# Second attention of a gated cross-attention network: the value product as three products of rounded parts

## The chip, the core and the metric

The kernel runs on one core of a Trainium2 chip, in one launch. The metric is the device time of that launch in microseconds, inputs and output in device memory. Its engines are TensorE (matrix products, PE in the rows, its weight loads PEld), VectorE (DVE), ScalarE (ACT), GpSimd (POOL) and SyncE (SP), which issues the DMAs. Each works through its own instructions in order; semaphores tie them together. Products are written to PSUM, in eight banks of 512 float32 elements per partition; TensorE reads its operands from SBUF.

## The reference

Two layers of gated cross-attention with feed-forward networks over 16 sequences of 256 tokens, width 256, all float32. The part that the change touches is the attention of the second layer, one head of width 256:

```python
def _L1_xattn_ref(q_in, k_v, Wq, bq, Wk, bk, Wv, bv):
    SCALE = EMBED ** (-0.5)
    q = q_in @ Wq + bq
    k = k_v @ Wk + bk
    v = k_v @ Wv + bv
    sim = jnp.einsum('bid,bjd->bij', q, k) * SCALE
    attn = jax.nn.softmax(sim, axis=-1)
    return jnp.einsum('bij,bjd->bid', attn, v)

x = x + jnp.tanh(g_xattn[0]) * _L0_xattn_ref(_layernorm(x), ctx_1024, ctx_1024, ...)
x = x + jnp.tanh(g_ffn[0]) * _L0_ffn_ref(_layernorm(x), ...)
x = x + jnp.tanh(g_xattn[1]) * _L1_xattn_ref(_layernorm(x), ctx_1024, ...)
x = x + jnp.tanh(g_ffn[1]) * _L1_ffn_ref(_layernorm(x), ...)
```

## The kernel before

The four lines of the reference are four stages, one after the other; x stays in SBUF (`x_all`) between them. Each stage is a block of five instruction streams, one per engine, and the next block's streams start when all of this one are over.

The second attention is the third stage. It works through the 16 sequences b in software-pipelined steps. Step k of `loop3` does, on each engine, parts of four neighbouring sequences: normalisation of b+3, transposes of the normalised x and of the context of b+2, query projection, value projection, scores and softmax of b+1, transposed probabilities and value product of b, and the residual addition of b-1. Four steps lead in (k = -3 to 0), a hardware loop makes three turns of four steps, and four steps end it. The scores' maximum (`aneg`) is taken 16 times, from the step k = -1 on.

Most products are already made from rounded parts: a float32 operand is split into a rounded part (suffix H, type float32r, written by ScalarE out of PSUM) and the remainder (suffix L, VectorE: PSUM less the H part), and a product is H by H, H by L and L by H. So are the query projection (`rows`, L1179), the value projection and the scores (`by_token`, L1190). The value product (L1232) is not: its operands `apT` (transposed probabilities, copied out of PSUM by ScalarE at L1097) and `av` (v times the gate, ScalarE at L1105) are plain float32, and each of its four matmuls in a step appears in the trace as two records. TensorE's transposes (L1170, L1214) are float32 as well.

The order of a step, engine by engine:
- TensorE: transposes of `mxn` and of the context; query projection; transposes of the probabilities `ap_` of b; value projection of b+1 into the one bank `v_b`; scores of b+1; value product of b into `o_b`.
- ScalarE: `axH`, `acH`, `aqH` (with the bias), `apT` of b, then the two exponentials of b+1 (they wait for `abias`), then `av` of b+1.
- VectorE: statistics of b+3 (L161, L164); the residual of b-1 (L1128, out of `o_b`); the reciprocal of the sums (L1133); `aqL` (L1116); `axL` and `acL` (L1111); the maximum `aneg` (L1143), `anm` and `abias`; `adot` of b+3 (L1157), `au` and `ausc`. In the last steps it also clips the weights of the next stage (L1152).
- GpSimd: the normalisation of b+3 from the statistics, `mxc` and `mxn`, then the addition of a bias row to `x_all` (L183).
- SyncE: loads the context of later sequences.

Semaphores count the results; `nth(n)` adds a fixed credit to a count. TensorE's value projection of b+1 waits until ScalarE has read `v_b` of b (`a_vb`), its transposes of the probabilities until the ones before were read (`a_pTs`), and the scores until both halves of `aqL` are there (`a_qL`).

Of the kernel before, what the change touches and what calls it, by code (L numbers as in the profile page):

```python
# [27 lines left out]
P = 128  # L28
# [14 lines left out]
def flamingo(nc, x, ctx, g_xattn, g_ffn, Wq0, Wk0, Wv0, Wo0, U1, V1, b1, U2, V2, b2,  # L43
# [11 lines left out]
    with ExitStack() as whole:  # L55
# [16 lines left out]
        def counted(name):  # L72
            s = sem(name)
            credits.append(s)
            return s
# [137 lines left out]
        def low_part(eng, i):  # L213
# [32 lines left out]
        a_s, a_max, a_bias, a_exp, a_inv, a_pT, a_pTs, a_o, a_res = (counted(n) for n in (  # L246
            "a_s", "a_max", "a_bias", "a_exp", "a_inv", "a_pT", "a_pTs", "a_o", "a_res"))
        a_row = counted("a_row")
        c_in = [sem("c_in0"), sem("c_in1")]

        t_ones, t_part, t_total, t_mean, t_quant, t_clip, t_turn, t_act, t_dve, t_rnd = (sem(n) for n in (
# [788 lines left out]
        ausc = sb("ausc", [P, 2, TB], F32, p3)  # L1040
        anm = sb("anm", [P, TB], F32, p3)
        adot = sb("adot", [P, TB, D], F32, p3)
        av = sb("av", [P, TB, D], F32, p3)
        aneg = sb("aneg", [P, TB], F32, p3)
        abias = sb("abias", [P, TB], F32, p3)
        asum = sb("asum", [P, TB], F32, p3)
        ainv = sb("ainv", [P, TB], F32, p3)
        ap_ = sb("ap", [P, TB, SEQ], F32, p3)
        apT = sb("apT", [P, TB, SEQ], F32, p3)
        xT_b, cT_b, q_b, v_b, pT_b, o_b = bank[0:6]  # L1050
        s_bank3 = bank[6:8]

# [13 lines left out]
        with nc.Block() as block:  # L1066
# [15 lines left out]
            @block.scalar  # L1082
            def _(act):
                def step(b0, k):
                    b, par = b0 + k, k % 2
                    if inside(b0, k + 2, NB):
                        act.wait_ge(a_xT, nth(b + 3))
                        act.activation(axH[:, par, :, :], halves(xT_b), ACT.Copy).then_inc(a_xTH, 1)
                        act.wait_ge(a_cT, nth(b + 3))
                        act.activation(acH[:, par, :, :], halves(cT_b), ACT.Copy).then_inc(a_cTH, 1)  # L1090
                    if inside(b0, k + 1, NB):
                        act.wait_ge(a_q, nth(b + 2))
                        for m in range(KD):
                            act.activation(aqH[:, m, :], q_b[:, m * SEQ:(m + 1) * SEQ], ACT.Identity, bias=keyT[:, m:m + 1]).then_inc(a_qH, 1)
                    if inside(b0, k, NB):
                        act.wait_ge(a_pT, nth(b + 1))
                        act.activation(apT[:, :, :], halves(pT_b), ACT.Copy).then_inc(a_pTs, 1)  # L1097
                    if inside(b0, k + 1, NB):
                        act.wait_ge(a_bias, nth(b + 2))
                        for t in range(TB):  # L1100
                            act.activation(ap_[:, t, :], s_bank3[1 - par][:, t * SEQ:(t + 1) * SEQ], ACT.Exp, bias=abias[:, t:t + 1],
                                           scale=SCALE, accum_out=asum[:, t:t + 1]).then_inc(a_exp, 1)
                        act.wait_ge(a_v, nth(b + 2))
                        act.wait_ge(a_o, nth(TB * (b + 1)))
                        act.activation(av[:, :, :], halves(v_b), ACT.Identity, scale=gates[:, 1:2]).then_inc(a_vb, 1)  # L1105
                loop3(act, step)

            @block.vector
            def _(dve):
# [9 lines left out]
                def step(b0, k):  # L1119
# [13 lines left out]
                        dve.reciprocal(ainv[:, :], asum[:, :]).then_inc(a_inv, 1)  # L1133
                    if inside(b0, k + 1, NB):
                        low_biased(KD * (b + 1), a_qH, aqL, q_b, keyT, aqH, a_qL)
                    if inside(b0, k + 2, NB):
                        dve.wait_ge(a_xTH, nth(b + 3))
                        low(axL[:, par, :, :], halves(xT_b), axH[:, par, :, :], a_xTL)
                        dve.wait_ge(a_cTH, nth(b + 3))
                        low(acL[:, par, :, :], halves(cT_b), acH[:, par, :, :], a_cTL)  # L1140
# [12 lines left out]
                    if inside(b0, k + 3, NB):  # L1153
# [6 lines left out]
                        dve.tensor_scalar(au[:, 1 - par, :], au[:, 1 - par, :], rowC[:, 0:1], None, ALU.add).then_inc(a_row, 1)  # L1160
                        dve.wait_ge(a_row, nth(2 * (b + 3) + 1))
                        dve.tensor_scalar(ausc[:, 1 - par, :], au[:, 1 - par, :], SCALE, None, ALU.mult).then_inc(a_row, 1)
                loop3(dve, step)

            @block.tensor
            def _(pe):
# [28 lines left out]
                def step(b0, k):  # L1195
# [12 lines left out]
                        rows(q_b, (wqkH, wqkL), axH[:, nxt, :, :], axL[:, nxt, :, :], a_q)  # L1208
                    if inside(b0, k, NB):
                        pe.wait_ge(a_exp, nth(TB * (b + 1)))  # L1210
                        pe.wait_ge(a_pTs, nth(b))
                        for j in range(TB):
                            for t in range(TB):
                                i = pe.transpose(pT_b[:, j * SEQ + t * P:j * SEQ + (t + 1) * P], ap_[:, t, j * P:(j + 1) * P], ident[:, :])  # L1214
                        i.then_inc(a_pT, 1)
                    if inside(b0, k + 1, NB):
                        pe.wait_ge(a_cTL, nth(b + 2))
                        pe.wait_ge(a_vb, nth(b + 1))
                        if isinstance(b0, int) and b0 + k == -1:
                            pe.wait_ge(w_low, len(splits) - 1)  # L1220
                        by_token(v_b, acH[:, nxt, :, :], acL[:, nxt, :, :], wv3H, wv3L, a_v)
# [2 lines left out]
                        pe.wait_ge(a_exp, nth(TB * b))  # L1224
                        by_token(s_bank3[nxt], aqH, aqL, acH[:, nxt, :, :], acL[:, nxt, :, :], a_s)
                    if inside(b0, k, NB):
                        pe.wait_ge(a_pTs, nth(b + 1))
                        pe.wait_ge(a_vb, nth(b + 1))
                        pe.wait_ge(a_res, nth(TB * b))
                        for t in range(TB):  # L1230
                            for j in range(TB):
                                i = pe.matmul(o_b[:, t * D:(t + 1) * D], apT[:, j, t * P:(t + 1) * P], av[:, j, :],  # L1232
                                              start=(j == 0), stop=(j == TB - 1))
                            i.then_inc(a_o, 1)
                loop3(pe, step)
        p3.close()
# [263 lines left out]
```

## Time and profile before

| | us |
|---|---|
| median of 3 runs | 939.62 |
| lowest, highest | 938.69, 939.63 |
| the profiled execution, its device time | 941.95 |
| its span in the trace, first to last instruction | 940.1 |
| TensorE busy | 874.9 (93%) |
| VectorE busy | 615.8 (66%) |
| ScalarE busy | 657.8 (70%) |
| GpSimd busy | 485.5 (52%) |
| mean granted TensorE clock | 0.983 |

All times are microseconds from the start of the span. A timeline row has a start, a duration, the engine, the line of the kernel, the operation, output and inputs by the program's names, and in brackets the idle time ahead of it with what ended it ("issue" is time in which the engine waited for nothing that the profile shows). Matmuls are pipelined: a record lasts longer than the distance to the next, so for TensorE's pace one reads starts, not durations; the same holds in part for VectorE and ScalarE, whose next instruction may start 0.1 us ahead of the last one's end.

### The profile page before, as it was taken

How to read it: one execution, taken by the hardware profiler on the slowest of the kernel's cores; microseconds unless marked ns; L12 is line 12 of the kernel's file. 1: busy time of each engine (PE TensorE's matmuls, PEld its weight loads, DVE VectorE, ACT ScalarE, POOL GpSimd, SP SyncE). 2: the span in 40 equal slices, each digit the busy share in tenths (PEclk: the TensorE clock that was granted, in tenths of full speed). 3: DMA queues.
4: the chain of work that ended last, by engine and by line, in shares of the span. 5: the costliest groups of instructions: out<-in, count | busy, mean ns of one | idle time of the engine just before them, and what ended most of it. 6: DMA issues, size and time to landing. Idle time of an engine off the chain costs nothing. (4 is left out here: it accounts for less than half of the span.)

```text
span 940.1 us, 23167 instructions
## 1 busy us (share of the span) xinstructions
PE 874.9 (93%) x6914; PEld 718.0 (76%) x6914; DVE 615.8 (66%) x2230; ACT 657.8 (70%) x1816; POOL 485.5 (52%) x989
## 2 busy tenths in 40 slices
PE   4899999999999999999999699996999996899996
PEld 3689988898898998998998555453899994566664
DVE  2466666666666666666666645544788875999994
ACT  3677777777778787777777455553455553898996
POOL 2655355535553555455544413364555534788883
PEclk9899999999999999999999989999999998999999
DMA  7200000000000000040000000000111100011001
GB/s 199 76 24 2 23 22 22 0 22 22 22 0 22 22 22 0 22 156 0 0 1 2 24 0 1 0 1 12 34 35 33 33 12 1 1 35 36 25 33 57
DMA packets 26547, 24.88 MB, mean 26 GB/s; under 512 B 5248, under 2 KB 25856, under 8 KB 26496
## 3 DMA queue, kind: packets, MB, share of 16 engines
q1 hardware_dynamic: 26208, 24.26, 8.6%
q8 instruction: 24, 0.39, 0.2%
q14 instruction: 27, 0.22, 0.1%
q10 hardware_dynamic: 288, 0.00, 0.0%
HBM read 20.06 MB, written 4.19 MB: 26 GB/s over the span
## 5 line engine op out<-in xcount | busy, mean ns | idle before, releaser
L391 POOL TENSOR_SCALAR probs<-probs,rowinv 128x128 f32<-128x128 f32 x256 | 95.2, 372 | 165.1 <-DVE rowinv L561 163.7
L466 ACT ACTIVATE probs<-probs,negmax 128x256 f32<-128x256 f32 x256 | 127.3, 497 | 0.0
L392 POOL TENSOR_SCALAR probs<-probs,rowinv 128x256 f32<-128x256 f32 x256 | 122.4, 478 | 0.0
L707 PE MATMUL banks<-ident,probs 128*128 128x128 f32 x768 | 107.9, 276 | 1.9 <-POOL probs L392 1.9
L561 DVE RECIPROCAL rowinv<-rowsum 128x4 f32<-128x4 f32 x128 | 22.5, 176 | 129.9 <-ACT probs L466 129.9
L555 DVE CUSTOM_DVE_ANT_0 probs<-banks,mask 128x256 f32<-128x256 f32 x256 | 107.5, 420 | 0.0
L694 PE MATMUL banks<-k_sb,q_sb 64*128 64x256 f32 (+1 forms) x1024 | 102.2, 340 | 3.3 <-ACT q_sb L457 2.6
L464 ACT ACTIVATE probs<-probs,negmax 128x128 f32<-128x128 f32 x256 | 100.3, 392 | 0.8 <-DVE negmax L555 0.8
L694 PEld LDWEIGHTS banks<-k_sb,q_sb 64*128 64x128 f32 x1024 | 86.2, 188 | 18.2 <-issue 11.6
L721 PE MATMUL banks<-probsT,v_sb 128*64 128x256 f32 (+1 forms) x1024 | 97.3, 332 | 1.3 <-DVE probsT L565 1.3
L707 PEld LDWEIGHTS banks<-ident,probs 128*128 128x128 f32 x768 | 86.6, 142 | 5.6 <-POOL probs L392 3.0
L553 DVE CUSTOM_DVE_ANT_0 probs<-banks,mask 128x128 f32<-128x128 f32 x256 | 73.3, 286 | 25.7 <-PE banks L694 24.9
L721 PEld LDWEIGHTS banks<-probsT,v_sb 128*64 128x64 f32 x1024 | 63.6, 136 | 28.4 <-DVE probsT L565 1.7
L736 PE MATMUL banks<-WoH,oH 128*128 128x256 f32 x256 | 77.8, 304 | 4.4 <-DVE oL L535 4.4
L676 PE MATMUL banks<-xTH,WqH 128*128 128x256 f32 x256 | 78.4, 306 | 0.5 <-ACT v_sb L451 0.5
L565 DVE COPY probsT<-banks 128x384 f32<-128x384 f32 x128 | 70.9, 554 | 10.0 <-PE banks L707 9.5
L471 ACT ACTIVATE probsT<-banks 128x384 f32<-128x384 f32 x128 | 61.6, 481 | 22.1 <-PE banks L707 20.0
L676 PE MATMUL banks<-xTH,WqL 128*128 128x256 f32 x256 | 72.8, 284 | 0.0
L676 PE MATMUL banks<-xTL,WqH 128*128 128x256 f32 x256 | 72.8, 284 | 0.0
L736 PE MATMUL banks<-WoH,oL 128*128 128x256 f32 x256 | 72.4, 283 | 0.0
L736 PE MATMUL banks<-WoL,oH 128*128 128x256 f32 x256 | 72.3, 282 | 0.0
L896 ACT ACTIVATE fh<-banks,b1T 128x512 f32<-128x512 f32 x64 | 41.2, 684 | 28.0 <-PE banks L950 27.9
(241 smaller groups left out, 2445.5 us busy)
## 6 DMA issues: line engine op xcount, KB each, us to landing
x_all<-in_x_dram SPq DMA_DIRECT2D x16, 256.0 KB, 2.8
ctx_sb<-in_ctx_dram SPq DMA_DIRECT2D x16, 256.0 KB, 3.0
ctx<-in_ctx_dram SPq DMA_DIRECT2D x16, 256.0 KB, 2.7
out_dram<-x_all SPq DMA_DIRECT2D x16, 256.0 KB, 2.1
raw<-in_L_xattn_W_q_dram SPq DMA_DIRECT2D x1, 1024.0 KB, 8.0
raw<-in_L_xattn_W_o_dram SPq DMA_DIRECT2D x1, 1024.0 KB, 11.4
raw<-in_L_ffn_w_gate_dram SPq DMA_DIRECT2D x1, 1024.0 KB, 7.4
raw<-in_L_ffn_w_up_dram SPq DMA_DIRECT2D x1, 1024.0 KB, 10.1
```

The source lines that it names most:

```text
L391: pool.tensor_scalar(probs[:, r, 0:P], probs[:, r, 0:P], rowinv[:, r, 0:1], 1.0, ALU.mult, ALU.mult)
L392: pool.tensor_scalar(probs[:, r, P:BLK], probs[:, r, P:BLK], rowinv[:, r, 1:2], 1.0, ALU.mult, ALU.mult).then_inc(norm_done, 1)
L464: act.activation(probs[:, r, 0:P], probs[:, r, 0:P], ACT.Exp, bias=negmax[:, r, 0:1], scale=-1.0, accum_out=rowsum[:, r, 0:1])
L466: act.activation(probs[:, r, P:BLK], probs[:, r, P:BLK], ACT.Exp, bias=negmax[:, r, 1:2], scale=-1.0, accum_out=rowsum[:, r, 1:2]).then_in ...
L553: dve.tensor_tensor_reduce(probs[:, r, 0:P], first, mask[:, P:2 * P], -1.0, -MASKED * 10, ALU.add, ALU.min, negmax[:, r, 0:1])
L555: dve.tensor_tensor_reduce(probs[:, r, P:BLK], second, mask[:, :], -1.0, -MASKED * 10, ALU.add, ALU.min, negmax[:, r, 1:2]).then_inc(max_d ...
L565: dve.tensor_copy(probsT[:, pr, 0, :], pT_bank[0][:, 0:BLK]).then_inc(pT_even, 1)
L676: i = pe.matmul(prep_bank[:, pr * SEQ:(pr + 1) * SEQ], w[:, k, cols], c[:, par, k, :], start=(n == 0), stop=(n == 3 * KD - 1))
L694: i = pe.matmul(s_at[(pr, h)][t], q_sb[rows, pr, t * P:(t + 1) * P], k_sb[rows, par, 0:(t + 1) * P], start=True, stop=True)
L707: i = pe.transpose(pT_bank[h][:, n * P:(n + 1) * P], probs[:, r, c:c + P], ident[:, :])
L721: i = pe.matmul(o_bank[h * DK:(h + 1) * DK, pr * SEQ + t * P:(pr + 1) * SEQ], v_sb[:, par, t * DK:(t + 1) * DK], probsT[:, pr, h, t * SEQ: ...
L736: i = pe.matmul(wo_bank[:, t * D:(t + 1) * D], o[:, pr, t * P:(t + 1) * P], w[:, 2 * j + pr, :], start=(j == 0 and n == 0), stop=(j == QB ...
```

## The change

The transposed probabilities and v are kept as rounded part and remainder. ScalarE's two evacuations write the rounded parts `apTH` and `avH` in place of `apT` and `av`. VectorE makes the remainders: `apTL` with a tensor_tensor (transposed probabilities in PSUM less `apTH`), right behind `aqL`, and `avL` with one scalar_tensor_tensor (v in PSUM times the gate, less `avH`), at the end of the step. Both have 512 elements per partition. TensorE makes twelve matmuls of rounded type for each sequence in place of four of float32. Two new semaphores, `a_pTl` and `a_vl`, take the place of `a_pTs` and `a_vb` in TensorE's waits: the bank of the transposed probabilities, the bank of v and the value product now wait for VectorE where they waited for ScalarE.

```diff
-        av = sb("av", [P, TB, D], F32, p3)
+        avH, avL = (sb(n, [P, TB, D], F32R, p3) for n in ("avH", "avL"))
-        apT = sb("apT", [P, TB, SEQ], F32, p3)
+        apTH, apTL = (sb(n, [P, TB, SEQ], F32R, p3) for n in ("apTH", "apTL"))
 ...
 @block.scalar
                         act.wait_ge(a_pT, nth(b + 1))
-                        act.activation(apT[:, :, :], halves(pT_b), ACT.Copy).then_inc(a_pTs, 1)
+                        act.activation(apTH[:, :, :], halves(pT_b), ACT.Copy).then_inc(a_pTs, 1)
 ...
                         act.wait_ge(a_o, nth(TB * (b + 1)))
-                        act.activation(av[:, :, :], halves(v_b), ACT.Identity, scale=gates[:, 1:2]).then_inc(a_vb, 1)
+                        act.activation(avH[:, :, :], halves(v_b), ACT.Identity, scale=gates[:, 1:2]).then_inc(a_vb, 1)
 ...
 @block.vector
                     if inside(b0, k + 1, NB):
                         low_biased(KD * (b + 1), a_qH, aqL, q_b, keyT, aqH, a_qL)
+                    if inside(b0, k, NB):
+                        dve.wait_ge(a_pTs, nth(b + 1))
+                        low(apTL[:, :, :], halves(pT_b), apTH[:, :, :], a_pTl)
 ...
                         dve.tensor_scalar(ausc[:, 1 - par, :], au[:, 1 - par, :], SCALE, None, ALU.mult).then_inc(a_row, 1)
+                    if inside(b0, k + 1, NB):
+                        dve.wait_ge(a_vb, nth(b + 2))
+                        dve.scalar_tensor_tensor(out=avL[:, :, :], in0=halves(v_b), scalar=gates[:, 1:2], in1=avH[:, :, :].bitcast(F32),
+                                                 op0=ALU.mult, op1=ALU.subtract).then_inc(a_vl, 1)
 ...
 @block.tensor
                         pe.wait_ge(a_exp, nth(TB * (b + 1)))
-                        pe.wait_ge(a_pTs, nth(b))
+                        pe.wait_ge(a_pTl, nth(b))
 ...
                         pe.wait_ge(a_cTL, nth(b + 2))
-                        pe.wait_ge(a_vb, nth(b + 1))
+                        pe.wait_ge(a_vl, nth(b + 1))
 ...
-                        pe.wait_ge(a_pTs, nth(b + 1))
-                        pe.wait_ge(a_vb, nth(b + 1))
+                        pe.wait_ge(a_pTl, nth(b + 1))
+                        pe.wait_ge(a_vl, nth(b + 1))
                         pe.wait_ge(a_res, nth(TB * b))
                         for t in range(TB):
+                            n = 0
                             for j in range(TB):
-                                i = pe.matmul(o_b[:, t * D:(t + 1) * D], apT[:, j, t * P:(t + 1) * P], av[:, j, :],
-                                              start=(j == 0), stop=(j == TB - 1))
+                                for p, v in ((apTH, avH), (apTH, avL), (apTL, avH)):
+                                    i = pe.matmul(o_b[:, t * D:(t + 1) * D], p[:, j, t * P:(t + 1) * P], v[:, j, :],
+                                                  start=(n == 0), stop=(n == 3 * TB - 1))
+                                    n += 1
                             i.then_inc(a_o, 1)
```

In the built program, VectorE's instructions of a step inside the hardware loop, from the reciprocal to the maximum of the scores, stand like this before (sizes are partitions by elements, and the line is that of the respective file):

```order
L1133 RECIPROCAL ainv<-asum 128x2
L1115 REGISTER_ALU
L1116 SCALAR_TENSOR_TENSOR aqL<-banks,keyT,aqH 128x256 x2
L1111 TENSOR_TENSOR axL<-banks,axH 128x512
L1111 TENSOR_TENSOR acL<-banks,acH 128x512
L1143 TENSOR_REDUCE aneg<-banks 128x2
```

and like this after:

```order
L1134 RECIPROCAL ainv<-asum 128x2
L1116 REGISTER_ALU
L1117 SCALAR_TENSOR_TENSOR aqL<-banks,keyT,aqH 128x256 x2
L1112 TENSOR_TENSOR apTL<-banks,apTH 128x512
L1112 TENSOR_TENSOR axL<-banks,axH 128x512
L1112 TENSOR_TENSOR acL<-banks,acH 128x512
L1147 TENSOR_REDUCE aneg<-banks 128x2
```

`apTL` stands between `aqL` and `axL`. At the end of a step and the beginning of the next, VectorE has before:

```order
L1160 TENSOR_SCALAR au<-au,rowC 128x2
L1161 REGISTER_ALU
L1162 TENSOR_SCALAR ausc<-au 128x2
L161 ISA
L161 BN_STATS mst<-x_all 128x6
```

and after:

```order
L1164 TENSOR_SCALAR au<-au,rowC 128x2
L1165 REGISTER_ALU
L1166 TENSOR_SCALAR ausc<-au 128x2
L1169 SCALAR_TENSOR_TENSOR avL<-banks,gates,avH 128x512
L161 ISA
L161 BN_STATS mst<-x_all 128x6
```

`avL`, with its wait for ScalarE's `avH`, stands ahead of the statistics of the next step. On TensorE, the end of the scores, the value product and the next step's transposes are before:

```order
L1190 MATMUL banks<-acL,aqH 128x256
L1190 MATMUL banks<-acH,aqL 128x256
L1232 MATMUL banks<-av,apT 128x256 x4
L1199 REGISTER_ALU
L1170 MATMUL banks<-ident,mxn 128x128 x4
```

and from the same place after, the first six of the twelve matmuls:

```order
L1198 MATMUL banks<-acL,aqH 128x256
L1198 MATMUL banks<-acH,aqL 128x256
L1242 MATMUL banks<-avH,apTH 128x256
L1242 MATMUL banks<-avL,apTH 128x256
L1242 MATMUL banks<-avH,apTL 128x256
L1242 MATMUL banks<-avH,apTH 128x256
L1242 MATMUL banks<-avL,apTH 128x256
L1242 MATMUL banks<-avH,apTL 128x256
```

Four matmuls of float32 become twelve of the rounded type; nothing else moves on TensorE.

## Rows read from the trace of the kernel before

**Rows 1.** The page, part 1: engines' busy us, share of the span, instructions
```profile
PE 874.9 (93%) x6914; PEld 718.0 (76%) x6914; DVE 615.8 (66%) x2230; ACT 657.8 (70%) x1816; POOL 485.5 (52%) x989
```

**Rows 2.** Busy time by stretch; last: granted TensorE clock, DMA share, GB/s
```profile
640.00:654.00 14.00, 9.36 (x46) 4.47 (x44) 6.21 (x20) 5.42 (x9) 4.77 (x7) 1.00 0.04 9
654.00:664.00 10.00, 7.22 (x40) 7.01 (x41) 5.40 (x15) 3.32 (x5) 7.30 (x9) 0.66 0.13 40
664.00:784.00 120.00, 116.56 (x850) 108.23 (x848) 92.59 (x293) 59.57 (x154) 54.95 (x66) 1.00 0.09 27
```

**Rows 3.** VectorE's timeline, starts of `aneg`; columns: start us, us, engine, line
```profile
671.90 0.69 DVE L1143 TENSOR_REDUCE aneg<-banks 128x2 f32<-128x512 f32 x1 [0.60 <-PE banks L1190]
...
763.80 0.69 DVE L1143 TENSOR_REDUCE aneg<-banks 128x2 f32<-128x512 f32 x1 [0.58 <-PE banks L1190]
...
771.38 0.69 DVE L1143 TENSOR_REDUCE aneg<-banks 128x2 f32<-128x512 f32 x1 [0.60 <-PE banks L1190]
...
778.06 0.69 DVE L1143 TENSOR_REDUCE aneg<-banks 128x2 f32<-128x512 f32 x1 [1.78 <-PE banks L1190]
```

**Rows 4.** Timeline of VectorE, a plain step and what follows a loop turn
```profile
725.48 0.69 DVE L1143 TENSOR_REDUCE aneg<-banks 128x2 f32<-128x512 f32 x1 [0.60 <-PE banks L1190]
...
727.72 0.17 DVE L1162 TENSOR_SCALAR ausc<-au 128x2 f32<-128x2 f32 x1
727.84 0.75 DVE L161 BATCH_NORM_STATS2 mst<-x_all 128x6 f32 x2
...
729.92 0.17 DVE L1133 RECIPROCAL ainv<-asum 128x2 f32<-128x2 f32 x1
730.39 0.88 DVE L1116 SCALAR_TENSOR_TENSOR aqL<-banks,keyT,aqH 128x256 fp32r<-128x256 f32 x2 [0.30 <-ACT aqH L1094]
731.18 0.68 DVE L1111 TENSOR_TENSOR axL<-banks,axH 128x512 fp32r<-128x512 f32 x1
731.78 0.68 DVE L1111 TENSOR_TENSOR acL<-banks,acH 128x512 fp32r<-128x512 f32 x1
733.06 0.69 DVE L1143 TENSOR_REDUCE aneg<-banks 128x2 f32<-128x512 f32 x1 [0.60 <-PE banks L1190]
...
734.22 0.43 DVE L1157 SCALAR_TENSOR_TENSOR adot<-mxn,rowW 128x256 f32<-128x256 f32 x1
...
735.96 0.75 DVE L161 BATCH_NORM_STATS2 mst<-x_all 128x6 f32 x2 [0.49 <-issue]
...
737.24 0.88 DVE L1128 SCALAR_TENSOR_TENSOR x_all<-banks,ainv,x_all 128x256 f32 x2 [0.20 <-issue]
```

**Rows 5.** Timeline of TensorE around the value product of the same step
```profile
723.74 0.39 PE L1190 MATMUL banks<-acH,aqH 128*128 128x256 f32 x1
...
725.28 1.89 PE L1232 MATMUL banks<-av,apT 128*128 128x256 f32 x8
727.00 0.60 PE L1170 MATMUL banks<-ident,mxn 128*128 128x128 f32 x4
...
729.67 0.36 PE L1190 MATMUL banks<-wv3H,acH 128*128 128x256 f32 x1
```

**Rows 6.** Timeline of VectorE, end of the stage before
```profile
649.11 1.41 DVE L852 SCALAR_TENSOR_TENSOR x_all<-banks,gates,x_all 128x512 f32<-128x512 f32 x2 [1.13 <-PE banks L973]
```

**Rows 7.** Timeline of ScalarE, evacuation of v in the plain step
```profile
727.57 0.69 ACT L1105 ACTIVATE av<-banks,gates 128x512 f32<-128x512 f32 x1
```

**Rows 8.** Timeline of the last value product and the last residual
```profile
781.67 1.99 PE L1232 MATMUL banks<-av,apT 128*128 128x256 f32 x8 [0.69 <-ACT apT L1097]
...
783.75 0.88 DVE L1128 SCALAR_TENSOR_TENSOR x_all<-banks,ainv,x_all 128x256 f32<-128x256 f32 x2 [2.17 <-PE banks L1232]
```

**Rows 9.** Timelines of GpSimd and VectorE, lead-in; of GpSimd, plain step
```profile
656.50 1.26 POOL L183 TENSOR_TENSOR x_all<-x_all,gbv 128x512 f32<-128x512 f32 x1
...
656.57 1.47 DVE L1157 SCALAR_TENSOR_TENSOR adot<-mxn,rowW 128x256 f32<-128x256 f32 x1 [2.27 <-POOL mxn L180]
...
732.43 1.27 POOL L183 TENSOR_TENSOR x_all<-x_all,gbv 128x512 f32 x1
```

More of the change, by code:

```diff
@@ L248, in flamingo @@
         a_row = counted("a_row")
+        a_pTl, a_vl = counted("a_pTl"), counted("a_vl")
         c_in = [sem("c_in0"), sem("c_in1")]
```

## Prediction

> **What bounds the kernel now.** First the page: TensorE is busy for 93% of the span, VectorE for 66% [rows 1]. These are means over four stages, so the stage that is changed has to be read by itself. It is the second attention, about 665 to 785 us. By stretches, TensorE is busy there for 116.6 of 120 us at a granted clock of 1.00, but VectorE for 92.6 of 120 us, far more than its mean [rows 2]. The change takes work from the first engine and gives work to the second, so the question is how much room VectorE has.
>
> For that I took one operation that stands once in every step, the maximum of the scores (`aneg`), and read its starts. From 671.90 to 763.80 us there are 12 intervals, 91.90 us, so 7.66 each [rows 3]; a plain one is 7.58 (725.48 to 733.06), one in which the hardware loop turns over is longer. Inside a plain step [rows 4], VectorE works without a gap except for 0.60 us ahead of `aneg`, where it waits for TensorE's score products, and 0.30 us ahead of `aqL`, where it waits for ScalarE's `aqH`, which in turn waits for TensorE. So VectorE's slack is 0.9 us in 7.58. TensorE's idle time in the whole stretch is 3.4 of 120 us [rows 2]. TensorE is the bound today, with VectorE close behind.
>
> **What the change takes from TensorE.** The eight records of the value product in a step take 727.00 - 725.28 = 1.72 us from start to start, 0.215 each [rows 5]. The products of rounded parts come every 0.12 us: from the first score product (723.74) to the value product (725.28) are 12 of them in 1.54 us, with a longer first one, so about 0.12 each in a stream [rows 5]. Twelve of them in place of eight records are 1.44 us. TensorE gains 0.28 us a step, 16 steps 4.5 us, if it stays the bound. That is the whole possible gain.
>
> **What it gives to VectorE.** `apTL` has the form of `axL` (512 elements, PSUM and SBUF in, rounded type out): 0.68 us, and the next starts after 0.60 (731.18 to 731.78) [rows 4]. `avL` is a scalar_tensor_tensor of 512 elements, which the attention does not have yet. Nearest from above is the one of the stage before with PSUM and SBUF in: two take 1.41 us, so 0.67 from start to start and 0.74 for one [rows 6]; from below `axL`'s 0.60. I take 0.67, since the operation is the same. Together 1.27 us a step against 0.9 of slack: 7.58 - 0.9 + 1.27 = 7.95 if VectorE never waited. So the added work does not fit even when its place is ideal.
>
> Its place is not ideal, because of **one added wait**. `avL` needs `avH`, which ScalarE makes after both exponentials, and these follow `abias`. In the step of before, `av` starts 727.57 - 725.48 = 2.09 us after `aneg` and lasts 0.69 [rows 7]: it ends at +2.78 and `avL` can start at +2.81. VectorE is done with `ausc` at 727.89, +2.41 [rows 4]. It stands for 0.40 us, and behind it in its queue are the statistics, the residual, the reciprocal and `aqL`, on which TensorE's score products wait. I follow the step from `aneg` at 0:
> - `avL` +2.81, next operation +3.48. Before, the statistics started at +2.36: 1.12 later.
> - From the statistics to the earliest start of `aqL` are 2.25 us (727.84 to 729.92 + 0.17) [rows 4]: `aqL` at +5.73. `aqH` has long been there, since the front of TensorE's step comes 0.28 earlier than now.
> - From `aqL` to the next `aneg` are 2.67 us (730.39 to 733.06), through the score products [rows 4]: +8.40.
> - VectorE by itself: `aqL` 0.79, `apTL` 0.60, `axL` 0.60, `acL` 0.68: also +8.40.
>
> So a step is 8.40 us, 0.82 more than a plain one, and TensorE then stands for some 1.4 us in each ahead of the score products.
>
> What I cost at nothing, and its cover: the value projection now waits for `avL` (its bank is read later). It starts 729.67 - 725.48 = +4.19 today, +3.91 after the gain, `avL` ends at +3.55: 0.35 us of cover [rows 5]; were it gone, the delay would still fall into TensorE's 1.4 us of idle time. The value product waits for `apTL` (+7.2) and starts after the scores (+8.2): 1 us. The transposes wait for the `apTL` of the step before, just as long gone. GpSimd's normalisation starts from the statistics and moves with them; its result is used a period later.
>
> **Loop turns and ends.** Where the loop turns, VectorE today has 0.49 us of idle "issue" ahead of the statistics and 0.20 ahead of the residual [rows 4], partly hidden behind TensorE. With VectorE the bound both count: 0.69 at two turns, and 0.36 at the loop's entry, where I take the half. Twelve intervals: 12 x 8.40 + 1.38 + 0.36 = 102.5 against 91.9: **+10.6**. The interval ahead of 671.90 has no residual yet, which makes room for `avL`, so I cost it at nothing; a plain step's 0.8 us is its upper bound. 763.80 to 771.38 has no statistics behind it, so `aqL` comes at about +4.7 where a plain step has it at +4.91, **-0.2**. 771.38 to 778.06 was short (6.68) since most is gone there [rows 3]; VectorE now has `avL` to +3.48, residual 0.88, reciprocal 0.17 and some 0.1 between them, so `aqL` +4.7 and 2.67 behind it: 7.4, **+0.7**. Then the end: today the last value product starts 781.67, 3.61 after `aneg`, and the residual at 783.75, 2.08 later [rows 8]. Now `avL`, residual and reciprocal stand ahead of `apTL`: +4.63, done +5.31, residual at 5.35 + 2.08 - 0.28 = +7.15 against +5.69: **+1.45**. The next stage starts only when this one is over, so all of it reaches the end. The sum is 10.6 - 0.2 + 0.7 + 1.45 = +12.6 us. The profiled span of 940.1 us becomes 952.7; on the median of the runs, 939.62, it is **952.2**.
>
> **A shared port, weighed.** In the lead-in, one `adot` (both inputs in SBUF) that started 0.07 us after a GpSimd addition lasted 1.47 us and ended 0.28 after it, where the one of the plain step takes 0.43 [rows 4, 9]. In a plain step that addition ends at 733.70 and `adot` starts at 734.22. Its end is 5.86 us after the statistics' start (727.84), that is 732.43 + 1.27 [rows 9], so in the new step at +3.48 + 5.86 = +9.34, and the next `adot` at +8.40 + 1.16 = +9.56. Clear by 0.2 us. The Trainium skill (SBUF — State Buffer, "Who interferes with whom") says that a VectorE instruction with two SBUF inputs contends with a GpSimd one that reads SBUF and that the later one blocks wholly, while one with at most one SBUF input does not contend. By that rule the row above is such a case, and the two added operations, with one input in PSUM, bring no new one: the sum stays. What could come is the old pair meeting, a rival below.
>
> **Rivals.**
> 1. *The wait is hidden, VectorE's work alone sets the step.* 8.00 instead of 8.40 (the chain above less 0.40; the sum by slack gave 7.95) in twelve intervals, and 0.4 less twice at the end: 5.6 less, **946.6**. For it: my `avL` start rests on ScalarE rows that another order could advance. Against: the exponentials' chain from `abias` is plain in the rows. Chance 0.12.
> 2. *Faster: TensorE stays the bound.* Place: the steady step. Then the 4.5 us are gained: **935.1**. It needs `aqL` at +4.91 - 0.28 = +4.63, and without `avL` the earliest is +4.61: `avL` and its wait would have to cost nothing where I count 1.12. Up to 0.30 of them a step stays as long as it is now, and that is the point from which the change turns slower. Chance 0.03, and 0.02 for a result within 0.2%.
> 3. *`adot` meets the GpSimd addition each step.* `adot` 1.47 in place of 0.43, of which 0.40 vanish in the wait for `avH`: 0.6 a step, 14 steps, 9 us: **961**. A longer step parts the pair again. Chance 0.06.
> 4. *TensorE's clock falls from 2.4 to 1.2 GHz with 1.4 us of idle in each step.* It does fall in this trace: 654 to 664 us, with 7.2 of 10 us busy, shows a mean of 0.66 [rows 2]. But 640 to 654 us, with 9.4 of 14 us busy, was still granted 1.00 [rows 2], and the new step is busy for some 7.0 of 8.4. If it fell for the scores behind the idle time: 12 products at 0.24 in place of 0.12, 1.4 us a step, 15 steps: **973**. Chance 0.05.
>
> My forecast has the remaining 0.72. The range takes in the first rival, and 4 us above for a longer `avL` (0.1 us each is 1.6), 0.05 more behind `aqL` (0.6), the first interval (0.8) and more loss at the turns: 946.4 to 956.5. Differences of 0.2%, 1.9 us, are about what can be told. Slower: 0.95, same 0.02, faster 0.03.
>
> **What would show it.** Right: starts of `aneg` 8.4 us apart; VectorE waiting some 0.4 us ahead of `avL` on ScalarE's `avH`, and almost nowhere else; TensorE idle ahead of the score products, on `aqL`, 1.4 us a step; the value product 1.4 us. Wrong: `avL` far from 0.74 us; a wait of the value projection for `avL`; a clock below 1.00 between 665 and 798 us; `adot` above 0.5 us.

## The result, and the profile after

| | before | after |
|---|---|---|
| median, us | 939.15 (4 runs) | 951.38 (4 runs) |
| lowest to highest | 937.35 to 939.63 | 951.12 to 956.03 |
| ratio, 95% interval | | 1.0144 (1.0121 to 1.0166) |
| span of the profiled execution | 940.1 | 949.3 |

The change makes the kernel slower, by 12.2 us in the medians; 952.2 was forecast. The changed kernel timed again later, beside other kernels (e5 below), gave 952.64 us and a ratio of 1.0135 (1.0120 to 1.0149).

Whole times scatter by some 5 us between runs of one kernel, and the granted clock with them: the run of 956.03 us has a mean of 0.979, the other three 0.984 to 0.986. The earlier stages are granted 1.2 GHz for more of one run than of another. The two profiles show it: from 500 to 600 us the granted clock is 0.95 before and 0.98 after, and the third stage, the first one that the change touches, takes its first `aneg` at 664.71 us before and at 660.25 us after. So the stage itself is best read from `aneg` to `aneg`. Starts from the timelines, and the ends of the last residual and of the span:

| us | before | after | forecast difference | difference |
|---|---|---|---|---|
| first `aneg` | 664.71 | 660.25 | 0 | -4.46 |
| first to second | 7.19 | 7.20 | 0 | 0.0 |
| twelve intervals | 91.90 | 102.57 | +10.6 | +10.67 |
| the next one | 7.58 | 7.27 | -0.2 | -0.3 |
| the last one | 6.68 | 7.19 | +0.7 | +0.5 |
| last `aneg` to the end of the last residual | 6.57 | 9.16 | +1.45 | +2.6 |
| from there to the end of the span | 155.47 | 155.66 | 0 | +0.2 |

The stage costs 13.5 us more where 12.6 was forecast, and this pair of profiles shows 9.2 because the earlier stages happened to be 4.5 us shorter in the second.

The page's first part and the busy time by stretch for the changed kernel (columns as in [rows 1] and [rows 2]):

```profile
PE 869.1 (92%) x6978; PEld 716.8 (76%) x6978; DVE 637.6 (67%) x2262; ACT 657.2 (69%) x1816; POOL 485.3 (51%) x989
```

```profile
664.00:784.00 120.00, 104.66 (x854) 101.17 (x855) 106.21 (x303) 54.18 (x142) 54.58 (x65) 1.00 0.08 25
```

The page hides it again: one per cent for either engine. In the stage TensorE's busy time fell from 116.6 of 120 us [rows 2] to 104.7 and VectorE's rose from 92.6 to 106.2. The bound has changed hands. VectorE's timeline of a plain step after, the counterpart of [rows 4]:

```profile
727.93 0.69 DVE L1147 TENSOR_REDUCE aneg<-banks 128x2 f32<-128x512 f32 x1
...
730.17 0.17 DVE L1166 TENSOR_SCALAR ausc<-au 128x2 f32<-128x2 f32 x1
730.75 0.75 DVE L1169 SCALAR_TENSOR_TENSOR avL<-banks,gates,avH 128x512 fp32r<-128x512 f32 x1 [0.40 <-ACT avH L1106]
731.42 0.74 DVE L161 BATCH_NORM_STATS2 mst<-x_all 128x6 f32 x2
...
733.49 0.17 DVE L1134 RECIPROCAL ainv<-asum 128x2 f32<-128x2 f32 x1
733.60 0.88 DVE L1117 SCALAR_TENSOR_TENSOR aqL<-banks,keyT,aqH 128x256 fp32r<-128x256 f32 x2
734.39 0.68 DVE L1112 TENSOR_TENSOR apTL<-banks,apTH 128x512 fp32r<-128x512 f32 x1
734.99 0.68 DVE L1112 TENSOR_TENSOR axL<-banks,axH 128x512 fp32r<-128x512 f32 x1
735.58 0.68 DVE L1112 TENSOR_TENSOR acL<-banks,acH 128x512 fp32r<-128x512 f32 x1
736.25 0.69 DVE L1147 TENSOR_REDUCE aneg<-banks 128x2 f32<-128x512 f32 x1
```

Only one wait is left, 0.40 us ahead of `avL`, on ScalarE's `avH`. `avL` lasts 0.75 us and holds its place for 0.67, `apTL` for 0.60. `aqL` starts at +5.67 and the step is 8.32 us. TensorE in the same step, the counterpart of [rows 5]:

```profile
734.53 0.39 PE L1198 MATMUL banks<-acH,aqH 128*128 128x256 f32 x1 [1.03 <-DVE aqL L1117]
...
736.05 0.29 PE L1242 MATMUL banks<-avH,apTH 128*128 128x256 f32 x1
...
737.48 0.60 PE L1178 MATMUL banks<-ident,mxn 128*128 128x128 f32 x4
```

The value product takes 1.43 us from start to start (1.72 before) and TensorE stands for 1.03 us ahead of the scores. The gain is there and is swallowed by the wait. The list of waits of 664 to 800 us says the same in sums (four of its lines):

```profile
PE banks L1198 <- DVE aqL L1117: 14.2, 12, 1.6
...
DVE avL L1169 <- ACT avH L1106: 7.4, 15, 1.1
...
PE banks L1242 <- DVE apTL L1112: 2.3, 1, 2.3
PE banks L1198 <- DVE avL L1169: 1.8, 3, 0.8
```

The columns are us in total, times, longest. TensorE's wait for `aqL` has a mean of 1.18 us and lies between 0.96 and 1.55. The last line is the value projection, which stood for `avL` three times: 0.80 us ahead of the second `aneg`, 0.54 us in the first of the twelve intervals and 0.46 us in the last interval; in no plain step.

Two things were not forecast. First, the interval at the loop's entry is 9.65 us. The timelines of VectorE and GpSimd there, and in a later step:

```profile
668.25 1.22 DVE L1150 TENSOR_TENSOR anm<-aneg,au 128x2 f32<-128x2 f32 x1
...
737.04 0.24 DVE L1150 TENSOR_TENSOR anm<-aneg,au 128x2 f32<-128x2 f32 x1
```

```profile
668.16 1.28 POOL L183 TENSOR_TENSOR x_all<-x_all,gbv 128x512 f32<-128x512 f32 x1
...
735.99 1.28 POOL L183 TENSOR_TENSOR x_all<-x_all,gbv 128x512 f32 x1
```

`anm` subtracts two elements from two and takes 0.16 us elsewhere. At 668.25 it starts 0.09 us into GpSimd's addition and ends 0.03 us after it; at 737.04 it meets the addition's last 0.23 us. In five of the twelve intervals `anm` is stretched in this way, to 0.24 to 0.30 us, besides the 1.22. In the kernel before it is 0.16 us in all 16 steps, in the plain step 0.15 us behind the addition's end (733.70, [rows 9]):

```profile
733.85 0.16 DVE L1146 TENSOR_TENSOR anm<-aneg,au 128x2 f32<-128x2 f32 x1
```

Second, the end of the stage, TensorE and VectorE after and the busy time there (counterpart of [rows 8]):

```profile
789.74 0.58 PE L1242 MATMUL banks<-avH,apTH 128*128 128x256 f32 x1 [2.35 <-DVE apTL L1112]
790.12 0.41 PE L1242 MATMUL banks<-avL,apTH 128*128 128x256 f32 x1
790.33 0.42 PE L1242 MATMUL banks<-avH,apTL 128*128 128x256 f32 x1
...
792.25 0.41 PE L1242 MATMUL banks<-avH,apTL 128*128 128x256 f32 x1
```

```profile
784.00:789.60 5.60, 2.52 (x20) 2.07 (x18) 3.82 (x10) 2.19 (x6) 0.00 (x0) 0.99 0.00 0
789.60:793.00 3.40, 2.93 (x12) 2.64 (x12) 0.92 (x3) 0.00 (x0) 0.00 (x0) 0.51 0.00 0
```

The last value product starts at +5.26 after `aneg`, where +5.35 was forecast, but its matmuls come every 0.21 us: the granted clock is 0.51 in that stretch, the level of 1.2 GHz.

### The profile page after: what moved, and what is told of

Read it like the earlier page. It is cut to its first block and busy times, and to the rows that moved or that the text cites. A ratio compares the mean times of both kernels' runs of the same rounds, so it can differ in the third digit from the quotient of the medians.

```text
span 949.3 us, 23329 instructions
## 1 busy us (share of the span) xinstructions
PE 869.1 (92%) x6978; PEld 716.8 (76%) x6978; DVE 637.6 (67%) x2262; ACT 657.2 (69%) x1816; POOL 485.3 (51%) x989
## 5 line engine op out<-in xcount | busy, mean ns | idle before, releaser
L1102 ACT ACTIVATE ap<-banks,abias 128x256 f32<-128x256 f32 x32 | 14.9, 470 | 69.8 <-DVE abias L1152 69.8
## 6 DMA issues: line engine op xcount, KB each, us to landing
raw<-in_L_xattn_W_o_dram SPq DMA_DIRECT2D x1, 1024.0 KB, 10.6
```

## The experiments

Each table entry "twelve" is the sum of the same twelve intervals of `aneg`, and "end" runs from the last `aneg` to the end of the last residual, both from the run's profile.

| run | twelve | end | median | ratio (95%) |
|---|---|---|---|---|
| before | 91.90 | 6.57 | | |
| after | 102.57 | 9.16 | 951.38 | 1.0144 (1.0121 to 1.0166) |
| e5, after again | 102.57 | 9.17 | 952.64 | 1.0135 (1.0120 to 1.0149) |
| e1, no `apTL` | 102.25 | 6.80 | 952.05 | 1.0144 (1.0108 to 1.0179) |
| e2, no `avL` | 89.10 | 6.51 | 937.04 | 0.9966 (0.9947 to 0.9985) |
| e3, `avL` behind the statistics | 93.95 | 7.92 | 947.84 | 1.0092 (1.0066 to 1.0119) |
| e4, float32 product | 102.53 | 10.02 | 957.17 | 1.0183 (1.0154 to 1.0211) |
| e6, bias addition behind `adot` | 107.33 | 7.92 | 959.73 | 1.0206 (1.0192 to 1.0219) |
| e9, bias addition behind `ausc` | 100.90 | 8.29 | 953.14 | 1.0144 (1.0117 to 1.0170) |
| e7, e3 and residual moved | 100.22 | 8.02 | 950.10 | 1.0107 (1.0085 to 1.0129) |
| e8, before and residual moved | 97.35 | 7.37 | 946.78 | 1.0078 (1.0061 to 1.0094) |
| e10, e7 and additions behind `ausc` | 90.36 | 8.18 | 938.93 | 0.9993 (0.9977 to 1.0009) |
| e11, after and filler at the end | 102.53 | 7.93 | 951.99 | 1.0131 (1.0103 to 1.0159) |
| e12, e10 and filler | 90.30 | 7.71 | 939.14 | 0.9998 (0.9987 to 1.0010) |

My theory was that the step is set by a chain: `aneg`, `abias`, the exponentials, `avH`, `avL`, the statistics and residual, `aqL`, the score products. The rival was the plain amount of VectorE's work.

**e1: the changed kernel without `apTL`.** TensorE waits for ScalarE's `apTH` in its place.

```diff
-                        dve.wait_ge(a_pTs, nth(b + 1))
-                        low(apTL[:, :, :], halves(pT_b), apTH[:, :, :], a_pTl)
-                                for p, v in ((apTH, avH), (apTH, avL), (apTL, avH)):
+                                for p, v in ((apTH, avH), (apTH, avL)):
```

> The changed kernel without apTL: VectorE makes avL alone, the value product has two terms (H by H, H by L), 8 matmuls a step. The third term is left out of the result. Theory 1 (the chain): the step is set by aneg, abias, the exponentials, avH, avL, the residual, aqL and the score products; apTL stands behind aqL and is not on it. A plain step stays at 8.3 us, the whole comes to 949 to 951.5 us, since only the end of the stage, where apTL is on the path, gets 0.7 us shorter. Theory 2 (the amount): VectorE's sum of work sets the step; 0.60 us a step go, 7.7 us a plain step, 942.5 to 944.5 us.

The twelve intervals are 102.25 us against 102.57: 0.60 us of work a step gone, and nothing gained. The time turns up as a wait of `aneg` on TensorE's scores, as the timeline of e1 shows:

```profile
730.59 0.75 DVE L1166 SCALAR_TENSOR_TENSOR avL<-banks,gates,avH 128x512 fp32r<-128x512 f32 x1 [0.40 <-ACT avH L1106]
...
736.10 0.69 DVE L1144 TENSOR_REDUCE aneg<-banks 128x2 f32<-128x512 f32 x1 [0.59 <-PE banks L1195]
```

The chain it is. The whole, 952.05 us, lies 0.5 above the range that I gave: the end is 2.4 us shorter, but the next stage was 2.4 us longer in that profile (158.04 us for 155.66), with 1.2 GHz at its start.

**e2: the changed kernel without `avL`.**

```diff
-                        dve.wait_ge(a_vb, nth(b + 2))
-                        dve.scalar_tensor_tensor(out=avL[:, :, :], in0=halves(v_b), scalar=gates[:, 1:2], ...).then_inc(a_vl, 1)
-                        pe.wait_ge(a_vl, nth(b + 1))
+                        pe.wait_ge(a_vb, nth(b + 1))
-                                for p, v in ((apTH, avH), (apTH, avL), (apTL, avH)):
+                                for p, v in ((apTH, avH), (apTL, avH)):
```

> The changed kernel without avL and its wait: VectorE makes apTL alone, the value product has two terms (H by H, L by H), TensorE waits for ScalarE's avH. The third term is left out of the result. Theory 1 (the chain): the wait for avH and 0.67 us of avL, 1.1 us together, leave the chain: a plain step of 7.2 to 7.3 us, whole 936 to 938.5 us, below the kernel before. Theory 2 (the amount): only the 0.67 us go, 7.6 to 7.7 us a step, 941 to 943 us.

937.04 us and plain steps of 7.16 to 7.30 us, as theory 1 had it. `avL` with its wait, and with the stalls that its lateness brings (below), costs 13.5 us in twelve intervals, 1.12 each; the prediction had worked out 1.12 without stalls. Held against e9 (below), which has no stalls, it is 11.8 us, 0.98 each. `apTL` alone fits.

**e3: `avL` behind the statistics of the next step**, same work.

```diff
                         batch_stats(dve, b + 3)
+                    if inside(b0, k, NB):
+                        dve.wait_ge(a_vb, nth(b + 1))
+                        dve.scalar_tensor_tensor(out=avL[:, :, :], ...).then_inc(a_vl, 1)
```

> The changed kernel with the same work, but avL one place later on VectorE: behind the statistics of the next step, so that avH is long there. Theory 1: the 0.40 us of wait leave the chain, a plain step of 7.9 to 8.0 us, whole 945.5 to 947.5 us, and no idle time ahead of avL; the value projection starts 0.3 us later on TensorE, inside its idle time. Rival (what costs is the work, wherever it stands, or the value projection now waits too long for avL): 8.3 us a step, 950.5 to 952 us.

Plain steps are 7.66 to 7.74 us, shorter than expected; the twelve are 93.95. VectorE's timeline in e3:

```profile
724.58 0.17 DVE L1170 TENSOR_SCALAR ausc<-au 128x2 f32<-128x2 f32 x1
724.70 0.75 DVE L161 BATCH_NORM_STATS2 mst<-x_all 128x6 f32 x2
725.52 0.25 DVE L164 BATCH_NORM_AGGREGATE mmv<-mst 128x2 f32<-128x6 f32 x2
725.69 0.72 DVE L1126 SCALAR_TENSOR_TENSOR avL<-banks,gates,avH 128x512 fp32r<-128x512 f32 x1
726.32 0.87 DVE L1133 SCALAR_TENSOR_TENSOR x_all<-banks,ainv,x_all 128x256 f32 x2
```

The wait is gone, which is 0.40 of the 0.6 us. The rest is `avL` starting 0.17 us behind the aggregation's start, where the residual used to start 0.28 to 0.45 behind it, and holding its place for 0.63 us. So moving one instruction gives back 8.6 of the 10.7 us. Some 1.7 of the 8.6 are the stretched `anm` (below): it is 0.16 us in every step of e3, and the interval of 9.65 is 7.95. The median, 947.84, is 0.3 us above the range that I gave and 3.5 us below that of after, less than the 8.6: its six runs lie from 943.84 to 950.29, and in the profiled one the next stage was 2.4 us longer than after's.

**e4: all of VectorE's work, but the float32 product.**

```diff
-        avH, avL = (sb(n, [P, TB, D], F32R, p3) for n in ("avH", "avL"))
+        avH, avL = sb("avH", [P, TB, D], F32, p3), sb("avL", [P, TB, D], F32R, p3)
-                                for p, v in ((apTH, avH), (apTH, avL), (apTL, avH)):
+                                for p, v in ((apTH, avH),):
```

and `apTH` in float32 likewise.

> The changed kernel with VectorE's and ScalarE's work and all its waits, but the value product of before: four float32 matmuls a step out of what ScalarE writes (in float32), the remainders computed and unused. Theory 1: TensorE has idle time in every step, so its gain of 0.28 us a step is not on the path: a plain step of 8.3 us as in the changed kernel, whole 951 to 953 us. Rival (TensorE's gain does count and the loss without it would be larger): 4.5 us more, 955 to 957 us.

In the steps theory 1 holds: 102.53 us, as after. In the whole time it missed: 957.17 us lie just above the rival's range of 955 to 957. The profile has the difference elsewhere: 0.3 in the interval behind the twelve, 0.9 at the end (10.02 for 9.16), 2.6 in the next stage (158.24 us), and 1.7 ahead of the stage. At the end of the stage TensorE's pace does count, and it ran there at 1.2 GHz. The 1.7 us ahead of the stage lie ahead of all that was edited; how much of the 2.6 us in the next stage is due to the float32 product is not shown.

**e5 and e6: the changed kernel again, and with GpSimd's bias addition held until `adot` is done.**

```diff
+                pool.wait_ge(a_u, nth(TB * (b + 1)))
             pool.tensor_tensor(x_b, x_b, gbv[:, :].unsqueeze(1).to_broadcast([P, TB, D]),
                                ALU.add).then_inc(m_bias, 1)
```

> The changed kernel unchanged, on the same chip and in the same rounds as the next three, so that they can be compared with it: 951 to 953 us, ratio to the kernel before 1.0144.

> The changed kernel, but GpSimd's addition of the bias row waits until VectorE's adot of the same sequence is done, so that no VectorE operation with two SBUF inputs (anm, adot) runs beside it in the third stage. Theory 1 (the trace of the changed kernel: anm of 1.22 us at 668.25 and of 0.24 us at 737.04, both beside that addition): these delays go; anm 0.16 us everywhere, the interval of 9.65 us becomes 8.6, those of 8.5 become 8.3, together 1.5 to 2.5 us less: 949 to 950 us. Rival (the long anm has another cause, as the first turn of the loop): intervals as in the changed kernel, no change.

e5 repeats the twelve intervals to the hundredth. e6 missed: 107.33 us and steps of 8.8 to 8.9. `anm` is 0.16 us everywhere now, as expected, but the next small operation is hit, in every step (VectorE and GpSimd of e6):

```profile
735.78 1.22 DVE L1169 TENSOR_SCALAR ausc<-au 128x2 f32<-128x2 f32 x1
```

```profile
735.68 1.29 POOL L186 TENSOR_TENSOR x_all<-x_all,gbv 128x512 f32 x1 [2.65 <-DVE adot L1164]
```

`ausc` multiplies two elements by a constant, with one input, in 0.17 us. It starts 0.10 us into the addition and ends 0.03 us after it. My theory that two inputs in SBUF are needed was wrong.

**e9: the addition held until `ausc` is done.**

```diff
+                        pool.wait_ge(a_row, nth(2 * (b0 + k + 4)))
+                        add_bias(pool, b0 + k + 3)
```

> The changed kernel, but GpSimd's bias addition waits until VectorE's ausc of the same sequence is done, not adot as in e6. Theory (a VectorE operation that reads and writes SBUF stands still while GpSimd's addition of 1.27 us runs: anm with two inputs, and, as e6 showed, also ausc with one input of two elements): anm 0.16 and ausc 0.17 us in every step, the interval of 9.65 us becomes 8.5 to 8.7, those of 8.5 become 8.3: twelve intervals of 100.5 to 101.3 us against 102.6, whole 949.5 to 951.5 us. Rival (the addition hurts wherever it stands, or what e6 lost came from its wait): 8.8 us a step as in e6, 958 us.

`anm` and `ausc` are 0.16 and 0.17 us throughout, the interval of 9.65 is 8.59, and the twelve are 100.90: 1.67 us less than after, and 6.4 less than e6 for the same wait two instructions later. The stall is real, and its price in the change is 1.7 us. The whole missed its range of 949.5 to 951.5: the medians (953.14, and 952.64 for e5) don't show the gain, and in e9's profile the next stage took 157.68 us, 2.0 more than after's.

**e7, e8: the residual taken from VectorE.** ScalarE scales, GpSimd adds, and only the last sequence's residual stays on VectorE; e7 on top of e3, e8 on the kernel before. In e7, e10 and e12 a constant of the next stage is also counted on another semaphore (`t_ones` for `t_rnd`), which frees one.

```diff
+                        for t in range(TB):
+                            act.activation(ares[:, t, :], o_b[:, t * D:(t + 1) * D], ACT.Identity, scale=ainv[:, 1 - par, t:t + 1]).then_inc(a_ao, 1)
+                        pool.wait_ge(a_u, nth(TB * (min(b + 4, NB) if isinstance(b, int) else b + 4)))
+                        pool.tensor_tensor(x_b, x_b, ares[:, :, :], ALU.add).then_inc(a_res, 1)
```

> Order as in e3 (avL behind the statistics), and the residual is taken from VectorE: ScalarE scales the output by the reciprocal of the sums into SBUF (two activations of 256 elements, in its idle time behind the transposed probabilities), GpSimd adds it to x (one addition of 512 elements, after adot); only the last sequence stays on VectorE. If VectorE's work is what costs the change its gain: VectorE has 6.8 us a step, TensorE is the bound again with its 0.28 us gained: a plain step of 7.25 to 7.35 us, twelve intervals of 88 to 89.5 us, whole 936 to 938.5 us, since the end of the stage stays longer by 2 us than before. Rival (TensorE gains nothing from three products even as the bound, or a new wait for ScalarE or GpSimd appears): 7.5 us or more, 939 us or more.

> The kernel before with the residual moved in the same way and nothing else. If TensorE is the bound there already, only the 0.1 to 0.2 us a step in which it waits for aqL and part of the loop's turn can go: a plain step of 7.4 to 7.5 us, twelve intervals of 89.5 to 90.5 us, whole 937.5 to 938.5 us. Rival (VectorE was the true bound of the kernel before too): under 7.2 us a step, under 935.5 us.

Both missed: 100.22 and 97.35 us. I had released GpSimd behind `adot` here too. e8 shows what it does to the kernel before, whose plain step went from 7.58 to 8.2 us although VectorE has 0.98 us less to do:

```profile
733.74 1.17 DVE L1164 TENSOR_TENSOR anm<-aneg,au 128x2 f32<-128x2 f32 x1
...
736.20 1.28 DVE L1180 TENSOR_SCALAR ausc<-au 128x2 f32<-128x2 f32 x1
```

Two stalls of about 1.0 and 1.1 us stand against the 0.98 saved.

**e10: as e7, with both additions behind `ausc`** (the bias addition as in e9).

```diff
-                        pool.wait_ge(a_u, nth(TB * (min(b + 4, NB) if isinstance(b, int) else b + 4)))
+                        pool.wait_ge(a_row, nth(2 * (min(b + 4, NB) if isinstance(b, int) else b + 4)))
```

> As e7 (avL behind the statistics, residual scaled by ScalarE and added by GpSimd), but both additions of GpSimd stand behind ausc, where e7 had anm and ausc beside them. Theory: without these collisions VectorE has 6.8 us a step and TensorE is the bound; its step is 7.3 us, or 7.5 where the value projection waits for avL: twelve intervals of 88.5 to 91 us against 91.9 before, whole 937 to 940.5 us. Rival (the move of the residual costs by itself): 8.3 us a step as in e7, 950 us.

The twelve are 90.36 us, 1.5 below the kernel before; plain steps are 7.30 to 7.59. TensorE is nearly the bound again, 87.0 of 90 us busy in the stretch of 672 to 762 us, where after has 76.7 and the kernel before, from 671 to 761 us, 89.0. The busy time of e10 and, from its list of waits in that stretch, TensorE's wait for `avL`:

```profile
672.00:762.00 90.00, 86.97 (x719) 84.31 (x718) 79.28 (x241) 55.92 (x144) 63.30 (x71) 1.00 0.11 33
```

```profile
PE banks L1224 <- DVE avL L1152: 2.8, 8, 0.7
```

So the three products do pay in a step once VectorE is out of the way, but only 1.5 us of the possible 3.4 (twelve times 0.28): the value projection now waits for `avL`, 2.8 us in eight steps. The end of the stage takes the 1.5 us back (8.18 for 6.57). The ratio is 0.9993 (0.9977 to 1.0009), no difference.

**e11, e12: twenty idle products where TensorE waits for the last `apTL`**, on top of after and of e10.

```diff
+                    if isinstance(b0, int) and b0 + k == NB - 1:
+                        for i in range(20):
+                            pe.matmul(q_b[:, 0:SEQ], wqkH[:, 0, 0:P], axH[:, par, 0, :], start=True, stop=True)
```

> The changed kernel with 20 idle products on TensorE (into the bank of the query projection, which nobody reads any more) where it waits for the last apTL, 2.35 us in the trace of the changed kernel. Theory (the last value product runs at 1.2 GHz because TensorE stood still ahead of it): the clock stays at 1.00 until the next stage, the last twelve matmuls come every 0.12 us in place of 0.21, and from the last aneg to the end of the last residual are 7.9 to 8.1 us in place of 9.16. The whole 1 to 2 us less than the changed kernel's 951.4 to 952.6 us, which the runs can hardly tell. Rival (the clock falls for another reason): 0.21 us apart again, 9.2 us.

> e10 with the same 20 idle products at the end of the stage. Twelve intervals of 90.4 us as in e10; from the last aneg to the last residual 6.9 to 7.2 us in place of 8.18, and the next stage 155.5 to 156.5 us. Theory (clock): 936.5 to 938.5 us, a little below the kernel before. Rival: as e10, 938.9 us.

In e11 the last matmuls come every 0.12 us and the end is 7.93 us for 9.16:

```profile
790.02 2.63 PE L1236 MATMUL banks<-axH,wqkH 128*128 128x256 f32 x20
792.62 0.39 PE L1245 MATMUL banks<-avH,apTH 128*128 128x256 f32 x1
792.84 0.28 PE L1245 MATMUL banks<-avL,apTH 128*128 128x256 f32 x1
792.96 0.28 PE L1245 MATMUL banks<-avH,apTL 128*128 128x256 f32 x1
```

So 1.2 us of the end are the pace of the last twelve matmuls at 1.2 GHz. That TensorE's idle time brings the lower clock is made likely by e11, not settled. The same two idle times, 0.87 and 2.34 or 2.35 us, stand without filler in e3, e6 and e9, and in all three the last value product started at full pace, 0.12 us apart. TensorE in e3 and in e6, and e6 by stretch from there:

```profile
781.25 0.39 PE L1242 MATMUL banks<-avH,apTH 128*128 128x256 f32 x1 [2.35 <-DVE apTL L1112]
...
782.66 0.29 PE L1242 MATMUL banks<-avH,apTL 128*128 128x256 f32 x1
```

```profile
798.33 0.39 PE L1245 MATMUL banks<-avH,apTH 128*128 128x256 f32 x1 [2.34 <-DVE apTL L1115]
...
799.74 0.28 PE L1245 MATMUL banks<-avH,apTL 128*128 128x256 f32 x1
```

```profile
800.00:806.00 6.00, 2.86 (x49) 2.70 (x48) 4.54 (x12) 4.22 (x5) 2.33 (x8) 1.00 0.00 0
```

In e6 the clock stays at 1.00 to 806 us, and end and next stage are 7.92 and 155.51 us, as in e11 (7.93 and 155.62) without e11's filler. In e3 and e9 it falls behind the product's start: their ends are short (7.92 and 8.29 us), but the next stage takes 158.09 and 157.68 us where after's takes 155.66. End and next stage together are 166.0 us in both, 164.8 in after, 163.4 in e6 and 163.6 in e11. This is why the whole times of e3 and e9 show less than their steps do. With this idle time and no filler the clock fell in four profiles (after, e5, e3, e9) and held in one (e6); with the filler it held in both (e11, e12).

e12 gains 0.5 us at the end, not the 1.0 to 1.3 expected. Its whole time missed too: 939.14 us is above the 936.5 to 938.5 of the theory, close to the rival's 938.9 and no different from before. No version tried beats the kernel before, except e2, which leaves out a term of the product.

## Why the prediction was right, and where it was not

- **The bound changes hands.** Right: VectorE's slack of 0.9 us against 1.27 us of new work; TensorE's gain of 0.28 us a step was measured (1.43 for 1.72 us), and e4 shows that it is not on the path in the steps.
- **`avL` and the added wait.** Right in place and nearly in size: 0.40 us of wait (forecast 0.40), 0.75 us for one (0.74), 1.12 us a step by e2 with the stalls in it and 0.98 without. `apTL` fitted beside the scores, as the tie of the two sums at +8.40 says: e1 takes it out and nothing moves.
- **The step.** Forecast 8.40 us, measured 8.25 to 8.33 where nothing stalls. The sum of twelve, 10.6 forecast and 10.67 measured, is right partly by luck: without the stalls e9 has 100.90 us, 1.6 below my 102.5, and the stalls bring 1.7. Two terms were too large: the step, and the loop's turns, where I counted 0.69 us each and e9's two intervals are 8.60 and 8.58 us, some 0.3 above its plain ones. TensorE's idle time ahead of the scores was forecast at 1.4 us and has a mean of 1.18.
- **The shared port, weighed.** This step failed, at a price of 1.7 us. I followed `adot` alone, found it "clear by 0.2 us" and gave the meeting a small chance. `adot` never met the addition in the steps of the loop; `anm`, which also has two SBUF inputs, stands ahead of it, at +0.80 where the addition ends at about +1.0, and was stalled. The prediction's own numbers give it, with the +0.79 at which `anm` starts in the kernel before: the addition ends at +9.34, and the next `anm` would start at 8.40 + 0.79 = +9.19. The Trainium skill (SBUF — State Buffer, "Who interferes with whom") counts tensor_scalar in a two-port mode among the operations that contend, beside those with two SBUF inputs. I had quoted only the two SBUF inputs. The traces agree with both: `anm` stood still for 1.06 us, and in e6 `ausc`, a tensor_scalar of two elements, for 1.05 us.
- **The first rival** (the wait hidden) was priced at 8.00 us a step and 5.6 us in all. e3 made it true: 7.7 us, 8.6 us in twelve intervals, 1.7 of them stalls. The residual's start behind the aggregation was a second small loss that I had not separated.
- **The last interval**: +0.7 forecast, +0.5 measured (my terms add up to `aqL` at +4.63, not +4.7, which makes it +0.6), the one before -0.2 and -0.3.
- **The end of the stage**: the term was mis-sized, +1.45 for +2.6. The start of the last value product was right to 0.1 us; that TensorE would run it at 1.2 GHz was not foreseen, which is 1.2 us by e11. I had put the clock's rival only into the steps, where the 0.96 to 1.55 us of idle time never lowered it (granted 1.00 from 664 to 784 us).
- **The signs of being wrong**: two of those that I named came. The value projection waited for `avL` three times, 1.8 us in all, in no plain step and to no measured cost: the first interval is 7.20 us for 7.19, and the scores of the other two started only behind `aqL`. And the clock was below 1.00 ahead of 798 us, at the end of the stage.

## What to carry to other kernels

An engine's slack in a step has to be held against the new work and against the place of each new wait: here one instruction with a wait, at the wrong one of two neighbouring places in VectorE's queue, cost 8.6 of 10.7 us, 1.7 of them because its delay pushed a small operation of VectorE's under one of GpSimd's. A faster product on an engine that then waits is worth nothing until the work that makes its operands has been moved off the engine behind it. When GpSimd works on SBUF in a loop, line up its long operations with VectorE's PSUM work, and look at every small SBUF operation beside them, not only the large ones.

## What was not expected of the hardware

- A VectorE operation of two elements, 0.16 or 0.17 us long, lasts until GpSimd's addition of 1.28 us ends: `anm` with two SBUF inputs (1.22 us) and `ausc`, a tensor_scalar with one (1.22 us). Operations with an input in PSUM beside such an addition kept their length (`acL` 0.68 us at 735.58, beside the addition from 735.99).
- GpSimd's multiplication of 1.04 us (`mxn`) does the same: in e10 it met `anm` with its last part, and `anm` was stretched to 0.30 to 0.39 us in nine steps.
- The same idle time of TensorE at the end of the stage (0.87 and then 2.35 us) was followed by 1.2 GHz at once in the changed kernel, somewhat later in e3 and e9, and not before the next stage was under way in e6. In e11, with idle products in its place, the clock held as in e6. When the clock falls decides between 163.4 and 166.0 us for the end and the next stage together.
